# A scan stage: the second block's convolution on TensorE, and the order of norm and softplus in the second step

### What does this kernel compute?

```python
x = x + layernorm(L2_attn(layernorm(x), ...))
x = x + layernorm(L2_ffn(layernorm(x), ...))

def L2_attn(x, ...):                       # d_inner 512, d_state 16, d_conv 4, dt_rank 64
    xz = einsum('bld,ed->ble', x, in_proj_w)
    xc, z = split(xz, 2, axis=-1)
    xt = depthwise causal convolution of xc along time, conv_w (512, 1, 4)
    xs = silu(xt + conv_b)
    dt, Bm, Cm = split(einsum('bld,rd->blr', xs, x_proj_w), ...)
    dt = softplus(einsum('blr,dr->bld', dt, dt_proj_w) + dt_proj_b)
    A = -exp(A_log)
    h = exp(dt * A) * h + dt * Bm * xs     # along time, for each of 512 x 16 states
    y = sum over states of h * Cm + D * xs
    return einsum('bld,ed->ble', y * silu(z), out_proj_w)

def L2_ffn(x, ...):                        # d_hid 1024, ternary weights with scales
    h = silu(tlin(x, w1)) * tlin(x, w2)
    h = gelu(tlin(h, h1)); h = gelu(tlin(h, h2))
    return tlin(h, w3)
```

### Which lines change?

Three things change. For block 1 only, the convolution is made by TensorE: sixteen diagonal matrices (four taps by four groups of channels) are made by ScalarE at the stage's start from the identity matrix, and each of the four channel groups becomes four matmuls with shifted inputs, summed in PSUM; the bias moves into the SiLU. In step 1 only, the table `FIRST` puts the MLP's statistics, norm and turned rows earlier, and the second half of the softplus two units later.

```diff
+FIRST = {"pre_l": 13, "turn_l": 14, "soften": 15, "log": 16, "remainder": 14, "pre_l_stats": 8, "pre_l_pow": 5}
...
+        diagonals = ha[:, 0:TAPS, :].rearrange("p j (c m) -> p j c m", m=P)
...
+        def slot(n, name):
+
+            if n == 1:
+                return FIRST[name]
+            return AT[name][1] if name in ("soften", "log", "remainder") else AT[name]
...
+            def convolve_second(c):
+
+                bank = place[f"in1.{c}"][0]
+                pe.wait_ge(tap_done, CT + c + 1)
+                for j in range(TAPS):
+                    last = nc.tensor.matmul(banks[:, bank, :], diagonals[:, j, c, :], xc[:, c, j:j + TB],
+                                            start=(j == 0), stop=(j == TAPS - 1))
+                last.then_inc(conv_ready, 1)
...
+                    if q == AT["xp_pe"] and n == 0:
+                        pe.wait_ge(diagonals_ready, 1)
+                        for c in range(CT):
+                            convolve_second(c)
...
             def take_x(n, i):
                 wait(act, xc_kept, n)
                 bank = full(act, f"in{n}.{i}")
+                if n == 1:
+                    nc.scalar.activation(xc[:, i, TAPS - 1:], banks[:, bank, :], ACT.Copy).then_inc(tap_done, 1)
+                    return
...
-                nc.scalar.activation(xs[n % 2][:, i, :], banks[:, bank, :], ACT.Silu).then_inc(taken[bank], 1)
+                offset = {"bias": conv_b[:, i:i + 1]} if n == 1 else {}
+                nc.scalar.activation(xs[n % 2][:, i, :], banks[:, bank, :], ACT.Silu, **offset).then_inc(taken[bank], 1)
...
             act.wait_ge(first_loaded, 16 * 3)
+            for j in range(TAPS):
+                for c in range(CT):
+                    last = nc.scalar.activation(diagonals[:, j, c, :], chip.ident[:], ACT.Copy, scale=taps[:, c, j:j + 1])
+            last.then_inc(diagonals_ready, 1)
             for i in range(CT):
                 take_x(0, i)
...
-                    if k == AT["pre_l"] and have:
+                    if k == slot(n, "pre_l") and have:
...
                     for i in range(CT):
-                        if k == AT["conv"][i] and more:
+                        if k == AT["conv"][i] and n and more:
                             convolve(n + 1, i)
+                    if n == 0 and k == AT["xs"][CT - 1]:
+                        v.wait_ge(conv_ready, 2 * CT)
+                        nc.vector.memset(xc[:, :, 0:TAPS - 1], 0.0).then_inc(xc_kept, 1)
```

More of the change, by code:

```diff
@@ L2546, in scan_and_mlp @@
         tap_done, conv_ready, xc_kept = s.sem("tap_done"), s.sem("conv_ready"), s.sem("xc_kept")
+        diagonals_ready = s.sem("diagonals_ready")
         skip_done = s.sem("skip_done")
@@ L2780, in _ @@
                         wait(g, y_ready, 2 * n)
-                    if i == AT["remainder"][1] // 2 + 2 and n < NB:
+                    if i == slot(n, "remainder") // 2 + 2 and n < NB:
                         g.wait_ge(softened, 2 * n + 2)
@@ L2798, in _ @@
                         residual(b)
-                    if i == AT["pre_l_pow"] and 0 <= b < NB:
+                    if i == slot(n, "pre_l_pow") and 0 <= b < NB:
                         pre_l.gpsimd(g, b)
@@ L3067, in _ @@
                             take(f"z{n}.{i}", zs[:, i, :], ACT.Silu)
-                    if k == AT["soften"][1] and n < NB:
+                    if k == slot(n, "soften") and n < NB:
                         soften(n, 1)
-                    if k == AT["log"][1] and n < NB:
+                    if k == slot(n, "log") and n < NB:
                         logarithm(n, 1)
-                    if k == AT["turn_l"] and have:
+                    if k == slot(n, "turn_l") and have:
                         for c in range(KC):
@@ L3278, in _ @@
                         post.statistics(v, lambda t: rows[:, t, :])
-                    if k == AT["pre_l_stats"] and have:
+                    if k == slot(n, "pre_l_stats") and have:
                         v.wait_ge(added, n)
@@ L3283, in _ @@
                         pre.statistics(v, lambda t: tokens(n + 1)[:, t, :])
-                    if k == AT["remainder"][1] and n < NB:
+                    if k == slot(n, "remainder") and n < NB:
                         remainder(n, 1)
```

### Where does the old version spend its time?

How to read it: one execution, slowest core, us unless ns; L and a number is a source line. 1 busy time by engine, 2 the same in 40 slices (tenths; PEclk the granted TensorE clock), 3 DMA queues, 4 the chain that set the end, 5 groups by cost and what they waited for, 6 DMA issues and landing times. The chain is left out here.

```text
span 4459.5 us, 103263 instructions
## 1 busy us (share of the span) xinstructions
PE 3974.1 (89%) x39268; PEld 2151.5 (48%) x39268; DVE 3387.1 (76%) x5859; ACT 2842.8 (64%) x4508; POOL 2061.6 (46%) x1888
## 2 busy tenths in 40 slices
PE   8899999877869942499999999999998999999888
PEld 4344444554638620245445454454454555555555
DVE  8899999565654469888888888887226888888586
ACT  3577777654444235688887888876124777777664
POOL 5122222331234549888888888878000222222322
PEclk9899999989978975699999999999998999999999
DMA  4211111014323434365555655555323222222000
GB/s 144 60 37 37 38 36 40 12 35 115 75 99 105 124 106 105 97 173 143 147 156 141 179 147 144 157 143 159 94 66 127 60 68 61 61 69 60 29 10 29
DMA packets 263623, 411.12 MB, mean 92 GB/s; under 512 B 52636, under 2 KB 139708, under 8 KB 263076
## 3 DMA queue, kind: packets, MB, share of 16 engines
q1 hardware_dynamic: 233480, 376.07, 30.6%
q0 software_dynamic: 6912, 18.88, 1.7%
q10 hardware_dynamic: 22848, 11.02, 1.0%
HBM read 351.85 MB, written 53.24 MB: 91 GB/s over the span
## 5 line engine op out<-in xcount | busy, mean ns | idle before, releaser
L1016 DVE CUSTOM_DVE_ANT_0 banks<-banks,l3s_table 128x1024 f32<-128x1024 f32 x512 | 620.1, 1240 | 100.7 <-PE banks L936 91.0
L1099 ACT ACTIVATE l3s_probs<-banks 128x512 f32<-128x512 f32 x1024 | 542.2, 595 | 230.2 <-PE banks L936 115.8
L2744 POOL TENSOR_TENSOR l_dbx<-l_u,l_bc 128x1024 f32<-128x1024 f32 x256 | 602.3, 2353 | 179.5 <-DVE l_u L3186 65.0
L1011 DVE TENSOR_REDUCE l0s_peak<-banks 128x1 f32<-128x1024 f32 x512 | 605.2, 1213 | 65.5 <-PE banks L936 64.7
L1099 ACT ACTIVATE l0s_probs<-banks 128x512 f32<-128x512 f32 x1024 | 536.1, 601 | 172.2 <-PE banks L936 170.4
L2754 POOL TENSOR_TENSOR l_ys<-l_ys,l_hc 128x1024 f32<-128x1024 f32 x232 | 547.8, 2361 | 41.8 <-DVE l_hc L3206 37.4
L3000 ACT ACTIVATE banks<-l_dt,l_decay 128x512 f32<-128x512 f32 x512 | 345.4, 686 | 218.4 <-DVE banks L3195 215.2
L2897 PE MATMUL banks<-l_ha,l_ring 128*128 128x512 f32 x1024 | 446.7, 593 | 0.1
L2897 PE MATMUL banks<-l_hb,l_ring 128*128 128x512 f32 x1024 | 442.9, 593 | 1.5 <-DMA l_ring<-in_l2f_stream 1.4
L3195 DVE TENSOR_TENSOR_SCAN banks<-banks,l_carry,l_dbx 128x512 f32<-128x512 f32 x256 | 329.5, 1289 | 76.1 <-ACT banks L3000 49.5
L3195 DVE TENSOR_TENSOR_SCAN banks<-banks,l_dbx 128x512 f32<-128x512 f32 x256 | 314.1, 1228 | 67.3 <-ACT banks L3000 39.3
(11 more groups left out here) (513 smaller groups left out, 7241.8 us busy)
## 6 DMA issues: line engine op xcount, KB each, us to landing
l_bc<-l_bc_rows SPq DMA_DIRECT2D x256, 512.0 KB, 5.3
l_ring<-in_l2f_stream SPq DMA_DIRECT2D x176, 512.0 KB, 6.5
l3s_table<-bias_table SPq DMA_DIRECT2D x16, 960.0 KB
qk_parts<-l0s_probs SPq DMA_DIRECT2D x96, 128.0 KB, 2.4
qk_parts<-l3s_probs SPq DMA_DIRECT2D x32, 384.0 KB, 3.4
y_rows<-l1f_out_b SPq DMA_DIRECT2D x80, 128.0 KB, 1.7
l0s_q_st<-qk_parts SPq DMA_DIRECT2D x64, 96.0 KB
l0s_k_st<-qk_parts SPq DMA_DIRECT2D x64, 96.0 KB
```

What stands on the lines that cost most here:

```text
L1011: nc.vector.tensor_reduce(out=peak[:, b % 2, t:t + 1], in_=s1[t % 2], axis=AX, op=ALU.max, negate=True).then_inc(s1_used, 1)
L1016: nc.vector.tensor_tensor_reduce(out=s1[t % 2], in0=s1[t % 2], in1=rows, scale=1.0, scalar=LOW, op0=ALU.add, op1=ALU.max, accum_out=peak[: ...
L1099: nc.scalar.activation(columns(probs[b % 2][:, t, :], half * 512, (half + 1) * 512), scores, ACT.Exp, scale=scale).then_inc(s2_used, 1)
L2744: nc.gpsimd.tensor_tensor(dbx[:, at:at + 2], u[:, 2 * mh:2 * mh + 2], bc[:, load % BR, 0].unsqueeze(1).to_broadcast([P, 2, TB]), ALU.mult)\
```

### How fast was the old version?

| | |
|---|---|
| median of 3 runs | 4467.24 us (4465.38 to 4478.55) |
| profiled execution, own time | 4461.61 us |
| profiled execution, span | 4459.5 us |
| TensorE busy | 3974.1 us (89%) |
| VectorE busy | 3387.1 us (76%) |
| ScalarE busy | 2842.8 us (64%) |
| GpSimd busy | 2061.6 us (46%) |
| first scan of the first step | 1656.39 us from the span's start |
| first gate product of the first MLP | 1865.80 us from the span's start |

### What was predicted before the run?

The prediction took VectorE and GpSimd together to pace the first step, and TensorE the stage from about 1866 us. Terms 6 + 1 - 0.6 gave about 6.4 us less, hence 4461 us, range 4453 to 4469 us.

### What happened to the run time?

Change in run time: -0.15%.

| | before | after |
|---|---|---|
| median of 22 runs each | 4468.05 us (4463.23 to 4479.82) | 4463.30 us (4455.30 to 4472.34) |
| ratio after to before | | 0.9985, 95% interval 0.9978 to 0.9992 |
| profiled execution, own time | 4461.61 us | 4464.94 us |
| profiled execution, span | 4459.5 us | 4463.1 us |
| VectorE busy | 3387.1 us | 3382.0 us |

The change makes the kernel faster by 4.75 us by the medians, and by 3.6 to 9.8 us by the interval of the ratio (0.0008 to 0.0022 of 4468 us); the ratio itself stands for 6.7 us. So the traces are compared by distances inside the stage.

What follows compares the result with a forecast made beforehand.

Steps and rivals of the forecast that it cites:

- the convolution: First step: 9.0 us of operations leave VectorE, GpSimd becomes the limit, mostly its 6.2 us wait is won; gain 6 us.
- the order: Second step: first MLP pair starts some 6 us earlier, four banks fill after two pairs; gain about 1 us.
- the diagonals: Stage's start: sixteen small ScalarE operations, 4 to 5 us, mostly in its 5.27 us idle time; cost 0.6 us.
- The strongest way to the other side: ScalarE stalls on convolutions by a slow TensorE, VectorE on the later softplus; the gain is eaten, ending at 4470 us.

### Why was the prediction right or wrong?

The forecast was 4461 us, 6.4 us less than before, made of 6 us from the convolution, 1 us from the order, less 0.6 us for the diagonals. The median fell by 4.75 us, to 4463.3 us, inside the range of 4453 to 4469 us and within 0.3% as forecast. Of the three terms, the one for the order had the wrong sign, the one for the convolution was too large, and the one for the diagonals too small to be seen. In the traces convolution and order together bring 1.9 to 3.1 us and not 7 us, so it is in part luck that the timed gain lies so near the forecast.

Some words for what follows. A step is the scan of one block of 512 tokens; the first output product is TensorE's work on the result of the first step and begins when that step is over; the first turned rows are TensorE's first work of the stage. A pair is one gate and one up product of the MLP, and eight of them follow in the second step. The gated half is the sum over states, of half of the channels, times the gate, made by VectorE; GpSimd waits for it before its next product.

**The main cause of the gain** is that with the convolution on TensorE the first step is 4.03 us shorter (163.94 to 159.91 us from its first scan to the first output product). This stood in every trace with the convolution moved, and with the reordering alone the step took 163.93 us. The kernel with the convolution moved alone came to the end of the eight gate-up pairs 3.38 us earlier, counted from the first scan. Its timed gain, 4466.48 against 4469.59 us, is not clear of the noise (ratio 0.9984 to 1.0002), so this rests on the traces.

**The convolution, forecast 6 us.** The mechanism was right: VectorE gives up 9.0 us of operations, and GpSimd becomes the limit at 4.6 us for two units, so less than half of it is won. The step that failed is the size: the prediction took 6.2 us of GpSimd's idle time before the gated half as the part to be won. That figure was the sum of two waits, 2.46 us for the first gated half and 3.76 us for the second, and both are there after the change. The first is counted from GpSimd's own last sum: VectorE's add ended 1.08 us after that sum both before and after the change, though it began 1.15 us ahead of the sum's end before and 2.58 us ahead of it after, and the multiplication by the gate follows. The second is three operations of VectorE in a row behind GpSimd's last sum. What went were five shorter waits for scans and their results, 3.89 us together. With five of GpSimd's sums cut, about 11 us of its work, the step lost only another 2.17 us: VectorE, at 3.98 us for two units, and ScalarE's table loads stand right behind.

The Trainium skill, "GPSIMD Engine Reference", section "Engine selection", puts GpSimd at about twice VectorE's time for elementwise operations of two inputs. The trace agrees: the sum over 128x1024 took 2.35 us on GpSimd, and VectorE's multiplication of two inputs of that shape by the gate 1.23 us.

**The diagonals, forecast to cost 0.6 us.** They take 4.78 us and hide behind the weights and TensorE's projection of block 0. With them at the start the first scan came 34.9 to 36.8 us after the first turned rows in five traces, without them there 34.6, 35.3 and 35.8 us; of two kernels traced side by side, the one with them moved had it 0.34 us earlier. Two traces of one and the same kernel differ by 1.87 us here, so this is no measured cost. From the start of the projection, ScalarE took the fourth channel group after 9.17 us before the change and after 9.23 and 9.14 us with it. So no cost is seen; a charge of 0.6 us is less than these times can show.

**The order, forecast to bring 1 us, cost 0.3 to 2.1 us.** From the first output product to the end of the eight pairs the five traces with the new order took 75.12 to 76.26 us, and the two with the old order 74.14 and 74.79 us. The prediction held that the first pair would start about 6 us earlier, that the banks would be full after two pairs, and that ScalarE's work ahead of the first gate was unchanged. Counted from the first output product, TensorE started the pair 6.7 us earlier, and ScalarE took the first gate after 51.98 us, against 51.25 us before, a little later than forecast; in between TensorE did two pairs and was idle for 3.9 to 5.0 us. The step that failed is the last one, from the earlier start to an earlier end: the prediction left out what the idle time does to TensorE. Behind the gap the granted clock was 0.51, the level of 1.2 GHz, for 4.7 us, and the other six pairs took 22.96 us. With the gap filled by computing the second pair twice, the clock stayed at 1.00, the six pairs took 20.67 us, and the eight ended 2.31 us earlier, 73.41 us after the first output product. That is 0.73 us better than before the change, and 1.38 us better than with the old order and the convolution moved, about the 1 us of the forecast: the term was right but for the clock.

The Trainium skill, "TensorE: Matmul & The Clock Gate", section "What's actually happening", says that the default state is throttled and that activity releases the throttle. By that rule a piece of work that starts early and then waits can lose more than it gained. The traces agree: the granted clock behind the gap was 0.50 to 0.64 over 4.7 us in the five traces that have it, and 1.00 with the gap filled.

**What stays open.** From the first scan to the end of the pairs the two traces of the whole change are 1.9 and 2.45 us shorter than before, and the one with the diagonals later 3.1 us; the timed gain is 4.75 us by the medians and at least 3.6 us by the interval of the ratio. Behind the pairs nothing of the rest is found: from their end to the first attention product of the next layer it is 1508.1 us before, 1509.4 and 1506.7 us with the whole change, and 1506.2 to 1511.1 us over all eight traces, a spread that goes with short falls of the granted clock (next section but one) and not with the change. One to three microseconds are unaccounted for. The start of the stage differs by up to 11.6 us between single traces (1619.4 to 1631.0 us), with no change ahead of it, so single traces can't place them; whether the changed program has an effect there was not tested.

The strongest way to the other side was said to be ScalarE stalling on a slow TensorE's convolution. It cost little: VectorE's waits for ScalarE beside the convolution were 0.21, 1.23 and 0.20 us, with GpSimd as the limit beside it. Its other half, VectorE waiting for the later softplus, cost no more: in the second step VectorE was idle for 1.25 us ahead of the softplus's remainder, against 0.72 us before.

### What carries over to other kernels?

Before work is taken off one of two engines that feed each other, compare their pace for the same unit of work: only the waits of the slower engine on the faster are there to be won, 3.9 of 9.0 us here, and a sum of waits in the profile has to be split by place first, since a wait at an ordered hand-over may stay. An early start of TensorE's work is worth only what its buffers can take: here two pairs ahead and then 4.4 us of idle time cost 2.3 us by the clock and gained 0.7 to 1.4 us, so start such a burst when it can run through, or give the engine something to do in the gap.

### What did the runs show of the hardware?

TensorE's granted clock also falls, for short, where TensorE has no idle time of note. The same piece of a step, from one set of turned rows to the next, has nearly the same instructions and work on every engine in these windows, of after and then of before:

```profile
1896.75:2052.08 155.33, 153.31 (x409) 76.01 (x408) 134.66 (x178) 129.93 (x160) 131.20 (x66) 1.00 0.57 154
```

```profile
1894.47:2051.39 156.92, 154.94 (x409) 77.05 (x408) 134.67 (x178) 129.94 (x160) 132.76 (x67) 0.99 0.57 155
...
2265.84:2422.82 156.98, 154.99 (x409) 77.39 (x408) 134.65 (x178) 129.93 (x160) 132.84 (x67) 0.99 0.56 157
```

Where the clock is 0.99 the piece takes 1.6 us more. Which steps are hit differs from execution to execution, with or without the change. Between 1900 and 3200 us, where TensorE is busy for about 1281 of 1300 us, such falls, read from short windows laid over the whole stretch, stand 2, 3 or 4 times in a trace (in the one of before near 2036, 2407 and 2964 us), and the distance behind the pairs goes with their number: 1506.2 to 1507.7 us in the four traces with two, 1508.1 to 1509.4 us in the three with three, 1511.1 us in the one with four. The two traces of the whole change had three and two, and so differ by 2.7 us, as much as the terms that this study is about. The distances of the first step repeated within 0.1 us all the same (159.85 to 159.91 us in five traces); there TensorE idles most of the time and is not the limit.
